# A graph network's third sum made of picked and gathered edges, with its lookup table built inside the same steps

## What was changed

- Pass 2 becomes like pass 1: of every eight groups the first four are a block that is picked, the other four are gathered. Pass 1 takes the same halves (before: the first 104 groups picked, the last 104 gathered), so the sums of the nodes are complete in order.
- Nodes are taken in pairs of tiles. A pair is normalised at two of the eight steps of a block, and a quarter of its table (four products, their copies, two stores) is made at the end of each step. ScalarE issues the stores.
- In passes 1 and 2 the steps run on without a break from one block to the next: TensorE picks two batches ahead, and VectorE works on three batches at once. The order on TensorE in one step is pick, send, the gathered group's products, then the table's piece. Pass 4 too picks across the border of a block.
- Each node's own edge in pass 2 is added ahead of the pass, by turning scaled rows into `big` with 98 transposes; a second split of the rows into bf16 parts precedes the pass. The row numbers of pass 3 are made after pass 2, not before it.

```diff
-BLOCKS = {1: 26, 4: 34}
+BLOCKS = {1: 26, 2: 26, 4: 34}
...
+TURN = 2 * SBG
+HALVES = NG // TURN
...
-HIDDEN = {1: {1: 0, 3: 1, 5: 2, 7: 3}, 4: {1: 0, 5: 1}}
+HIDDEN = {1: {0: 0, 2: 1, 4: 2, 6: 3}, 4: {1: 0, 5: 1}}
+HIDDEN[2] = HIDDEN[1]
...
+GROUPS = [NG, NG - PG[1], NG - PG[2], NG, NG - PG[4]]
...
+PIECES = [(0, 11), (11, 11), (22, 11), (33, 10)]
+PAIRS = NT // 2
...
+BANKS = 3
...
+        def pairs_whole(eng, g):
+            return eng.value_load(whole[0:1, bass.ds(g, 1)], min_val=0, max_val=PAIRS)
+
+        def next_pair(eng, g, done, step):
+
+            now = pairs_whole(eng, g)
+            before = eng.snap(done, min_val=0, max_val=PAIRS)
             with eng.If(now > before):
-                with eng.Fori(before, now) as t:
+                step(eng.snap(done, min_val=0, max_val=PAIRS - 1))
+                eng.reg_add(done, done, 1)
+
+        def next_piece(eng, h, made, built, step):
+
+            before = eng.snap(built, min_val=0, max_val=PAIRS)
+            with eng.If(eng.snap(made, min_val=0, max_val=PAIRS) > before):
+                step(eng.snap(built, min_val=0, max_val=PAIRS - 1), h)
+                if h == len(PIECES) - 1:
+                    eng.reg_add(built, built, 1)
+
+        def each_left_pair(eng, done, step):
+
+            before = eng.snap(done, min_val=0, max_val=PAIRS)
+            with eng.If(before < PAIRS):
+                with eng.Fori(before, PAIRS) as t:
                     step(t)
-            eng.reg_mov(done, now)
...
+        def piece_rounds(h):
+
+            r0, n = PIECES[h]
+            return [(4 * h + 2 * j + a, a, j0, r0 + j0, m) for j, (j0, m) in enumerate(((0, 7), (7, n - 7))) for a in range(2)]
+
+        def gathered(s, i, k):
+
+            return i * SLOTS + k if s in (0, 3) else i * TURN + (SBG + k)
+
+        def turn_group(s, i, f, k):
+
+            return gathered(s, i, k) + f * (gathered(s, 1, k) - gathered(s, 0, k))
...
+                def pick_weighed(i, f, first, last):
+
+                    def goes(q):
+                        return (q >= 0 or not first) and (q < NBATCH or not last)
+
+                    for q in range(NBATCH + (3 if last else 0)):
+                        at = ((BEFORE[h] + f) * NBATCH + q) + i * NBATCH
+                        if q < NBATCH:
+                            n, b = BATCHES[q][1], q % 2
+                            act.wait_ge(s_sent, at + 1)
+                            act.wait_ge(s_wgh, at + 1)
+                            carry_wait(act)
+                            nc.scalar.copy(slot_rows[b][:, 0:n, 0:D], by_tile(weighed[b][:, 0:n * D])).then_inc(s_high, 1)
+                        if goes(q - 1):
+                            n, b = BATCHES[(q - 1) % NBATCH][1], (q - 1) % 2
+                            act.wait_ge(s_rest, at)
+                            nc.scalar.copy(slot_rows[b][:, 0:n, D:2 * D], by_tile(rest[b][:, 0:n * D])).then_inc(s_mid, 1)
+                        if s == 1:
+                            if q % 2 == 0 and goes(q - 1):
+                                own_part(4 * i + (4 * f + q // 2 - 1))
+                            if q < NBATCH:
+                                t = 4 * i + (4 * f + q // 2)
+                                own_turned(t) if q % 2 else own_rows(t)
+                        if q - 1 in HIDDEN[s]:
+                            lay_out_next(s, i, HIDDEN[s][q - 1], f)
+                        if s == 2:
+                            if goes(q - 3):
+                                next_piece(act, (q - 3) % 4, made, built, build_piece)
+                            if q % 4 == 2 and goes(q - 3):
+                                next_pair(act, i * TURN + (f + q // NBATCH) * TURN, made, norm_pair)
+
...
+            def build_piece(t, h):
+
+                r0, n = PIECES[h]
+                if h == 0:
+                    act.wait_ge(tile[2]["made"], t + 1)
+                    act.wait_ge(blk[2]["u_ready"], t + 1)
+                    carry_wait(act)
+                    for a, y in enumerate((ps_h, ps_z)):
+                        nc.scalar.copy(big[2 * D:2 * D + D + 1, bass.ds(t * (2 * P) + a * P, P)], y[2 * D:2 * D + D + 1, P:2 * P])
+                act.wait_ge(s_t2[h % 2], t * 64 + (16 if h < 2 else 48))
+                carry_wait(act)
+                for a in range(2):
+                    nc.scalar.copy(row_stage[a][h % 2][:, 0:n, PAIR:PAIR + D],
+                                   O[:, bass.ds(t * (2 * D) + a * D, D)].unsqueeze(1).to_broadcast([P, n, D]))
+                for j, a, at, r, m in piece_rounds(h):
+                    act.wait_ge(s_round, t * BUILT + j + 1)
+                    nc.scalar.copy(row_stage[a][h % 2][:, at:at + m, 0:PAIR],
+                                   made_banks[j % BANKS][:, 0:m * PAIR].rearrange("p (r c) -> p r c", c=PAIR)).then_inc(s_copied, 1)
+                act.wait_ge(s_copied, t * BUILT + (4 * h + 5))
+                carry_wait(act)
+                for a in range(2):
+                    view = table2[bass.ds(t * (2 * P * RP) + a * (P * RP), P * RP), :].rearrange("(p r) c -> p (r c)", p=P)
+                    act.dma_start(view[:, r0 * ROW2:(r0 + n) * ROW2],
+                                  row_stage[a][h % 2][:, 0:n, :].rearrange("p r c -> p (r c)")).then_inc(s_t2[h % 2], 16)
+
+            def turn_own_rows():
+
+                m = tile[1]
+                for i in range(NB):
+                    act.wait_ge(m["h_turned"], 4 * BLOCKS[1] + i + 2)
+                    nc.scalar.copy(big[SPLIT:P, i * BT * P:(i + 1) * BT * P], wide[0:D, 0:BT * P]).then_inc(m["ht_ready"], 1)
 
...
+                def pick_weighed(i, f, first, last):
+                    if first:
+                        pick(i, f, 0)
+                        pick(i, f, 1)
+                    for q in range(NBATCH):
+                        if q + 2 < NBATCH or not last:
+                            pick(i, f, q + 2)
+                        if s == 1:
+                            t = 4 * i + (4 * f + q // 2)
+                            own_products(t) if q % 2 else turn_own(t)
+                        send(i, f, q)
+                        if q in HIDDEN[s]:
+                            multiply_group(s, i, HIDDEN[s][q], f)
+                        if s == 2:
+                            build_and_norm(i, f, q, first)
+                    if s == 2 and last:
+                        build_and_norm(i, f, NBATCH, first)
+
+                def build_and_norm(i, f, q, first):
+                    if q > 0 or not first:
+                        next_piece(pe, (q - 1) % 4, made, built, build_piece)
+                        if q % 4 == 0:
+                            next_pair(pe, i * TURN + (f + q // NBATCH) * TURN, made, norm_pair)
+
+                def pick_turn(i, f, last):
+                    for e in range(UNIT[s]):
+                        for q in range(NBATCH):
+                            if q + 1 < NBATCH or e + 1 < UNIT[s] or not last:
+                                pick(i, f * UNIT[s] + e, q + 1)
+                            send(i, f * UNIT[s] + e, q)
+                            if q in HIDDEN[s]:
+                                multiply_group(s, i, e * len(HIDDEN[s]) + HIDDEN[s][q], f)
+
...
+                        pick_turn(i, 0, False)
+                    pick_turn(0, TURNS[s] - 1, True)
+                else:
...
+            def norm_pair(t):
 
                 m = tile[2]
                 pe.wait_ge(m["staged"], t + 1)
                 carry_wait(pe)
-                nc.tensor.matmul(ps_z[:, 0:D], sums_t[:, :], w12[:, :], start=True, stop=True).then_inc(s_z, 1)
-                with pe.If(t > 0):
-                    table_products(pe.snap(tile_before, min_val=0, max_val=NT - 2))
+                for a in range(2):
+                    last = nc.tensor.matmul(ps_z[:, a * D:(a + 1) * D], sums_t[:, a * P:(a + 1) * P], w12[:, :], start=True, stop=True)
+                last.then_inc(s_z, 1)
                 pe.wait_ge(m["h_staged"], t + 1)
                 carry_wait(pe)
-                nc.tensor.transpose(ps_h[0:D, 0:P], hst[:, 0:D], ident[:, :]).then_inc(m["h_turned"], 1)
-                pe.reg_mov(tile_before, t)
-
-            def table_products(t):
+                nc.tensor.transpose(ps_h[:, 0:P], hst[:, :], ident[:, :]).then_inc(m["h_turned"], 1)
+
+            def build_piece(t, h):
 
                 m = tile[2]
-                pe.wait_ge(m["ht_ready"], t + 1)
-                carry_wait(pe)
-                nc.tensor.matmul(ps_t[0:D + 1, 0:P], a2a1[:, :], ht[:, :], start=True, stop=True).then_inc(m["made"], 1)
-                for r, (h, r0, n) in enumerate(BUILD):
-                    pe.wait_ge(s_copied, t * NBUILD + r + 1)
-                    nc.tensor.matmul(ps_wide[:, r % BANKS, 0:n * PAIR], ht[:, :],
-                                     w2f[:, 2 * r0:2 * (r0 + n), :].rearrange("p r c -> p (r c)"),
+                half = [slice(2 * D * a, 2 * D * a + D + 1) for a in range(2)]
+                if h == 0:
```

(194 more changed lines are left out.)

432 lines of the change are left out of this document (194 added, 238 removed).

## The computation

```python
def _L1_gnn_ref(x, edge_index, edge_weight, W, b):
    src, dst = edge_index[0], edge_index[1]
    deg = segment_sum(edge_weight, dst, n)
    dinv = where(deg > 0, rsqrt(maximum(deg, 1e-12)), 0.0)
    w_hat = -dinv[dst] * edge_weight * dinv[src]
    def prop(v):
        return segment_sum(w_hat[:, None] * v[src], dst, n)
    Tx1 = prop(x)
    Tx2 = 2.0 * prop(Tx1) - x
    return relu(x @ W[0] + Tx1 @ W[1] + Tx2 @ W[2] + b)
...
h = maximum(layernorm(x), 0.0); x = x + L0(h, 16 relations, edge_weight1)
h = maximum(layernorm(x), 0.0); x = x + L1(h, edge_weight)
h = maximum(layernorm(x), 0.0); x = x + L2(h, 86 relations, attention over edges)
h = maximum(layernorm(x), 0.0); x = x + mean over edges of h[src]
```

## Where the time went without the edit

| What | Value |
|---|---|
| time, median of 3 | 8599.99 us (8598.87 to 8601.44) |
| profiled execution, its own time | 8596.65 us |
| its span in the trace | 8594.8 us |
| PE busy | 5483.4 us (64%) |
| VectorE (DVE) busy | 4181.5 us (49%) |
| ScalarE (ACT) busy | 2495.9 us (29%) |
| GpSimd (POOL) busy | 6230.3 us (72%) |
| mean granted TensorE clock | 0.585 |
| chain that ended last | POOL 51%, issue 23%, DVE 11%, PE 7% |

### One profiled run, no edit

The page is one execution under the profiler, slowest core; times in us unless marked ns, Lnnn a source line. Parts: engine busy times, 40 slices in busy tenths (PEclk is TensorE's granted clock), DMA queues, the critical chain, the costliest instruction groups (busy, mean ns, idle before and its releaser), DMA issues.

```text
span 8594.8 us, 148874 instructions
## 1 busy us (share of the span) xinstructions
PE 5483.4 (64%) x36784; PEld 4273.4 (50%) x36785; DVE 4181.5 (49%) x13587; ACT 2495.9 (29%) x7676; POOL 6230.3 (72%) x6409
## 2 busy tenths in 40 slices
PE   5333333333467777677777777777777777785667
PEld 2222222222356666344444444467777777775556
DVE  5555555565677775222222222244444444448876
ACT  4444444444222221222222222221112121122221
POOL 2777777777577775777777777667777777757775
PEclk7555555555576666555555555555555555558887
DMA  6000000000122222333333333321111111113332
GB/s 157 14 14 14 14 14 14 14 14 14 37 50 50 50 52 43 86 114 114 114 114 113 116 113 105 118 53 41 41 41 41 41 41 41 41 35 82 84 83 64
DMA packets 432477, 515.37 MB, mean 60 GB/s; under 512 B 226241, under 2 KB 366561, under 8 KB 407069
## 3 DMA queue, kind: packets, MB, share of 16 engines
q1 hardware_dynamic: 227245, 350.02, 12.2%
q0 software_dynamic: 204912, 162.46, 10.8%
HBM read 265.36 MB, written 246.66 MB: 60 GB/s over the span
## 4 chain that ended last, share of the span: by engine, by line
POOL 51%; issue 23%; DVE 11%; PE 7%; DVEq 5%; DMA 2%; POOLq 1%; ACT 0%; SPq 0%; ACTq 0%
POOL arena L634 51%; DVE tbuf L1593 5%; DVE tbuf L1587 2%; PE ps_agg L972 2%; PE ps_t L1095 1%; DMA arena<-table,ibuf 1%; DVE msg L1613 1%; DVEq L1610 1%; PE ps_wide L1082 1%; DVEq L1356 1%; DVEq L458 1%; PE ps_t L1231 1%; DVEq L1615 1%; PE ps_wide L1280 0%; DVE msg L1608 0%
## 5 line engine op out<-in xcount | busy, mean ns | idle before, releaser
L634 POOL DMA_INDIRECT arena<-table,ibuf x3328 | 3154.0, 948 | 1138.4 <-issue 1041.1
L634 POOL DMA_INDIRECT arena<-nodes,ibuf x3072 | 3073.6, 1001 | 1126.4 <-issue 918.7
L972 PE MATMUL ps_agg<-mem_a,arena 128*32 128x80 f32 (+1 forms) x4736 | 636.9, 322 | 782.4 <-DVEq L1356 779.9
L972 PE MATMUL ps_agg<-mem_b,arena 128*32 128x80 f32 (+1 forms) x4736 | 602.2, 310 | 693.8 <-DVEq L1356 683.0
L972 PEld LDWEIGHTS ps_agg<-mem_a,arena 128*32 128x32 f32 (+1 forms) x4736 | 558.4, 164 | 876.4 <-DVEq L1356 815.4
L1151 PE MATMUL ps_wide<-w2f,ht 33*128 33x462 f32 (+1 forms) x1372 | 973.0, 899 | 0.0
L972 PEld LDWEIGHTS ps_agg<-mem_b,arena 128*32 128x32 f32 (+1 forms) x4736 | 525.0, 156 | 772.9 <-DVEq L1356 728.3
L1379 DVE TENSOR_TENSOR big<-big,ps_agg 32x80 f32 (+1 forms) x592 | 138.4, 234 | 1390.4 <-PE ps_agg L972 1338.9
L1151 PEld LDWEIGHTS ps_wide<-w2f,ht 33*128 33x128 f32 x1372 | 441.5, 330 | 549.9 <-issue 507.4
L1593 DVE TENSOR_SCALAR tbuf<-iota,at_f 128x256 bf16<-128x256 bf16 x2940 | 646.9, 297 | 9.6 <-issue 9.6
L1349 DVE TENSOR_TENSOR arena<-arena,ew_s 128x256 f32<-128x256 f32 x520 | 222.5, 428 | 814.4 <-DMA arena<-table,ibuf 413.5
(11 more groups left out here) (349 smaller groups left out, 9356.5 us busy)
## 6 DMA issues: line engine op xcount, KB each, us to landing
table<-tbuf SPq DMA_DIRECT2D x98, 1089.0 KB
table<-tbuf SPq DMA_DIRECT2D x98, 1039.5 KB
idx_a<-lows_d SPq DMA_DIRECT2D x300, 192.0 KB
arena<-table,ibuf POOLq DMA_INDIRECT x3328, 2.4
arena<-nodes,ibuf POOLq DMA_INDIRECT x3072
table<-tbuf SPq DMA_DIRECT2D x25, 1024.0 KB, 4.3
tbuf<-lows_d SPq DMA_DIRECT2D x120, 192.0 KB
idx_a<-lows_d SPq DMA_DIRECT2D x60, 224.0 KB
```

The lines of the kernel that those rows point to most:

```text
L634: nc.gpsimd.indirect_dma_start(out=INTO[s][:, k, c, 0:WIDTH[s]], out_offset=None, in_=TABLE[s], in_offset=bass.IndirectOffsetOnAxis(ap=ibu ...
L972: last = nc.tensor.matmul(ps_agg[ROW0[s]:ROW0[s] + CHN[s], 0:WIN], narrow[:, k, c, 0:CHN[s]], onehots[b][:, c, :], start=(c == 0), stop=(c ...
```

## Expected

The prediction took GpSimd's gathers as the bound, replaced in pass 2 by serial steps: +235 us in pass 2, +135 in pass 1, +100 extras, -25 in pass 4, summing to 9,045, taken as 9,000 us, range 8,450 to 9,350.

## Measured

New time over old: 1.0647, so slower.

The changed kernel takes 9158.15 us (median of 8 runs, 9150.91 to 9159.82) against 8600.2 us before: a ratio of 1.0647, 95% interval 1.0635 to 1.0658, or 558 us more.

What follows compares the result with a forecast made beforehand.

Steps and rivals of the forecast that it cites:

- GpSimd bounds passes 1 and 2 before: Passes 1 and 2 before the change: GpSimd issuing gathers sets the pace, one per 1.31 to 1.34 us.
- A step of pass 2 takes 11.6 us, 2,410 us in all: Pass 2's serial loop: 1.1 + 2.8 + 0.9 + 1.15 + 4.7 + 1 us, 208 times, 235 us more than before.
- the table took 3.2 us a step: Pass 2, table piece on TensorE: claimed 4.7 us of the step's sum, from 5.0 us for a quarter of a pair.
- a send: TensorE's send after VectorE's work in each step: claimed 0.86 us, 0.9 in pass 2's sum.
- the wait for a normalisation: Pass 2, wait for a pair's normalisation: estimated at 1 us a step.
- VectorE's part: Between pick and send: weighing, six comparisons and two remainders on VectorE, some 2.8 us a step with gaps.
- the 2,175 that the forecast compared with: Pass 2 before the change: 208 groups of eight gathered through GpSimd, claimed to take about 2,175 us.
- A step of pass 1 takes 5.9 us, 135 us more than before: Pass 1, same loop without the table: 5.9 us a step where the gathers allow 5.2, so +135 us.
- Turning rows, the second split and the last pairs add 100: Turning own rows, the second split and the last pairs after the loop: some 100 us added.
- The joins in pass 4 give back 25: Pass 4, picks joined across blocks: 25 us given back.
- The way to end faster: the bf16 picks lift the clock, and the table's pieces halve: Pass 2: higher clock halves table pieces, step 9 us, pass ends 300 us earlier, kernel about 8,500 us; faster 0.3.

## Afterwards

### Why the prediction was right

The forecast was slower, 9,000 us in a range of 8,450 to 9,350; the kernel took 9,158.

**Main cause.** Before, GpSimd's gathers set the pace of passes 1 and 2; in pass 1 four of them, some 5.2 us, fall on one step, which is one of the eight batches of a block of edges. The change made it the pace of the step itself, which is serial: TensorE picks the rows of the batch, VectorE weighs them, compares targets and forms remainders while TensorE stands idle, TensorE sends the rows to their targets, multiplies a gathered group in every second step and, in pass 2, makes a piece of the table (a quarter of what a pair of tiles needs). Pass 1 rose from 1,107 to 1,341 us and pass 2 from 2,218 to 2,559, although pass 2 gathers half as much. With nothing changed but the group's products moved ahead of the send, into TensorE's idle time, pass 1 takes 1,096 us, pass 2 2,317 and the kernel 8,660. With the table's piece moved there too (and its copies to the start of ScalarE's step), pass 2 takes 1,989 us and the kernel 8,324, 3.4% less than before. With TensorE's order kept and only VectorE's comparisons moved out of the way from pick to send, pass 1 takes 1,164 us and pass 2 2,407. So it is the order within the step, the send ahead of the products and pieces, that makes the mixed pass 2 a loss.

**The clock is part of the cause.** Ten products without use in TensorE's idle time raised pass 1's granted clock from 0.60 to 0.93 and gave back 178 of its 234 us. That is what a clock far above the 0.69 of before is worth, not what the fall from 0.69 to 0.60 cost: picks, sends and group's products took 3.40 us a step before and 3.73 after, as an estimate 69 us of the pass. With such products in pass 2 too the clock there went from 0.55 to 0.66, and 154 of 341 us came back. Moving the group's products fills the same idle time, so idle time and clock are not two sums to be added: the idle time lengthens the step, and with it unfilled the rest of the step ran at a lower clock. The Trainium skill, "TensorE: Matmul & The Clock Gate", section "What's actually happening", says that the clock is throttled by default and that activity releases it. The trace agrees in pass 1, 0.60 with the gaps and 0.93 with them filled; pass 3 stands at 0.50 while TensorE is busy 79% of the time, which that sentence alone does not account for.

Point by point:

- *GpSimd bounds passes 1 and 2 before.* Right: in 900 us of pass 1 its only wait of any size was the fixed gap of 0.3 us between two gathers, and in 1,500 us of pass 2 too (357.5 us in 1,173 gaps). After, it waits 1,048 of 1,800 us in pass 2 for buffers.
- *A step of pass 2 takes 11.6 us, 2,410 us in all.* Right: from the first pick (3,708.7) to the end of the last send (6,129.9) are 2,421 us, 11.6 for each of 208 steps. That the sum met so well is partly luck, as its terms were off in both directions: in the middle of the pass the table took 3.2 us a step instead of 4.7, a send 1.5 instead of 0.9 and the wait for a normalisation 1.8 instead of 1, a figure that had been set without a measurement; VectorE's part was 2.9 as against 2.8. The loop of before, from its first gather to the end of its last, took 2,133 us, not the 2,175 that the forecast compared with, so the loop itself lost 288 us instead of 235.
- *A step of pass 1 takes 5.9 us, 135 us more than before.* The mechanism was right, the size low: 6.4 us and 234. The term that was mis-sized most is the send, taken as 0.86 us from a single short one, while in that pass of the kernel before 170 of them took 1.22 us on average. In the changed kernel's pass 1 it took 1.43 us (246 us for 172 sends); 0.57 us more in 208 steps make 119, which covers the 99 that were missing.
- *Turning rows, the second split and the last pairs add 100.* Outside its 208 steps pass 2 spent 138 us (74 ahead, 64 behind), while before, 47 us went by ahead of its first gather and 38 behind its last; the net 53 is half of the estimate.
- *The joins in pass 4 give back 25.* They gave 34, with the clock of the whole stage up from 0.84 to 0.92.
- *The way to end faster: the bf16 picks lift the clock, and the table's pieces halve.* The clock did not do it: it rose from 0.50 to 0.55 only. Yet a piece fell from 5.0 to 3.3 us, which the forecast had not seen, because the products of a pair's two tiles, on partitions 0 to 32 and 64 to 96, overlap. With VectorE's comparisons moved, at a clock of 0.51, a piece took 3.6 us (461.62 us for 127), so the clock is the smaller part of this fall; with products without use in both passes, at 0.66, it took 3.0. It was not enough to end faster, as the waits of the step stayed.

Open: why moving VectorE's comparisons out of the way lowered pass 2's clock from 0.55 to 0.52 and took back part of that run's gain; how far pass 2 would fall at the full clock, which no run reached; and how pass 1's 234 us divide between waits and clock beyond the estimate above.

### What to carry to other kernels

When work is moved off the engine that sets the pace, write out the new step as a chain across the engines before counting busy time: here no engine was over 64% busy in pass 1 and the pace was lost all the same. Work that is ready belongs between a request and its answer, ahead of the instruction that waits; moving the group's products ahead of the send was worth some 500 us (9,158 to 8,660). Take durations of TensorE's terms as averages over many steps, not from one row, and ask at which clock the new step will run: here 0.86, 1.22 and 1.43 us stood for the same six products. Busy times of groups that may overlap are not to be added up; one sum for the line tells 393 us where two groups added gave 521.

### What the runs showed of the hardware

- Products whose result nobody reads made a stage shorter: pass 1 went from 1,341 to 1,163 us with 2,080 more products on TensorE, as the granted clock rose from 0.60 to 0.93.
- A busy TensorE is not a fast one: pass 3 stands at 0.50 with f32 products for 79% of the time, and the changed kernel's pass 4, mostly bf16 picks and sends, at 0.92 with 66%.
- Products of 33 rows on different partitions ran side by side: with tiles on partitions 0 to 32 and 64 to 96 two records of 462 columns started at 6,083.21 and 6,083.22 us, and a quarter of a pair's table took 3.6 us at a clock of 0.51, against 5.0 at 0.51 with all on partitions 0 to 32. No run changed the partitions alone.
